# conv1 of the first pair in fp32, a new sequence of loads and splits, and the last group's layer by pairs of batches

## The edit

In the rows stage: conv1 of pair 0 becomes one fp32 product of x and the scaled weight for each half of the depth, in place of three split products, so x of pair 0 is never split; the split of the weight is moved behind the first pair; the unsplit weight now lies over the buffers of x's parts. The order of loads changes, and six of them are issued by ScalarE's queue. The batch-norm scale and shift rows are broadcast by two products of 256 columns in place of four of 128, into two banks. VectorE's and ScalarE's splits of taps, weight and transforms are interleaved anew. Two of ten warm-up products are dropped. In each group's step, the node rows are normed ahead of x's low part on VectorE. For the last group, the results of the group before it are written by ScalarE in two halves, the support and row norms go by pairs of batch entries, and its results are stored in halves. The core of the diff (names of new semaphores, tile sizes and the counts of the output stores are left out):

```diff
@@ -49,15 +49,17 @@
...
 SE_ROWS = 2 * 32 + SE
+SCALED = 5
+SHIFT_ROWS = 9
 CONV1_SPLIT = 11
-TAPS_SPLIT = 13
-SETUP = 15
+SETUP = 13
+TAPS_SPLIT = 15
...
 W_OUT = D + SE_COLS
-WARM_UP = 10
+WARM_UP = 8
@@ -177,11 +179,11 @@
         return ctx.enter_context(nc.semaphore("tr_" + name))
-    w_at = upper.free[0][0]
     w = [sb(f"conv1_{part}", [P, KT, W_OUT], F32R) for part in ("low", "high")][::-1]
-    w_raw = over("conv1_raw", w_at, [P, KT, W_OUT], F32)
     x = [sb(f"x_{i}", [P, KT, 2 * P]) for i in range(2)]
+    x_at = upper.free[0][0]
     xp = [[sb(f"x_{part}_{i}", [P, KT, 2 * P], F32R) for part in ("high", "low")] for i in range(2)]
+    w_raw = over("conv1_raw", x_at, [P, KT, W_OUT], F32)
@@ -204,7 +206,7 @@
...
     c_banks, f_banks, t_banks = banks
-    b_bank = c_banks[2]
+    scale_rows, shift_rows = c_banks[2][:, 0:D], f_banks[0][:, 0:D]
@@ -270,8 +272,10 @@
...
         def load_x(q):
-            if q >= 2:
-                sp.wait_ge(s_xl, q - 1)
+            if q == 2:
+                sp.wait_ge(s_c, 2)
+            elif q > 2:
+                sp.wait_ge(s_xl, q - 2)
@@ -283,16 +287,9 @@
...
                              taps[:, groups(q)[part[0]]:groups(q)[part[-1]] + 1]).then_inc(s_taps[q % 2][n], 16)
-        sp.dma_start(tdft[:], tap_dft).then_inc(s_tdft, 16)
         sp.dma_start(taps_in[0][:, 0:OFIRST], taps[:, 0:OFIRST]).then_inc(s_taps_first, 16)
-        sp.dma_start(bn[:, 0:4], bn1).then_inc(s_bn_in, 16)
-        sp.dma_start(ident[:], identity).then_inc(s_ident, 16)
+        sp.dma_start(taps_in[0][:, OFIRST:], taps[:, OFIRST:OSTEP]).then_inc(s_taps[0][0], 16)
         sp.dma_start(w_raw[:, :, 0:D], conv1_wT).then_inc(s_w_in, 16)
-        sp.wait_ge(s_pool, 5)
-        sp.dma_start(w_raw[:, :, D:D + SE], w_seT.rearrange("(k p) m -> p k m", p=P)[:, :, 0:SE]).then_inc(s_w_in, 16)
-        for row in (0, 32):
-            sp.dma_start(se_raw[row:row + 1, 0:SE], se_bias[0:SE].rearrange("s o -> o s")).then_inc(s_se_in, 16)
-        sp.dma_start(taps_in[0][:, OFIRST:], taps[:, OFIRST:OSTEP]).then_inc(s_taps[0][0], 16)
@@ -323,9 +320,9 @@
...
                                    ALU.subtract).then_inc(s_il, 1)
-        for q in range(PAIRS):
-            pool.wait_ge(s_xh, q + 1)
+        for q in range(1, PAIRS):
+            pool.wait_ge(s_xh, q)
@@ -333,7 +330,9 @@
...
             act.wait_ge(s_x[q % 2], 16 * (q // 2 + 1))
-            if q >= 2:
+            if q == 2:
+                act.wait_ge(s_w, CONV1_SPLIT)
+            elif q > 2:
@@ -346,23 +345,31 @@
...
                 act.wait_ge(s_c, b + 1)
+                if q == 1:
+                    act.wait_ge(s_w, TAPS_SPLIT)
...
                 act.activation(hp[q % 2][0][:, b % 2, :], c_banks[b % 3][:, 0:D], ACT.Relu).then_inc(s_hh, 1)
-        taps_high(groups(0)[:OFIRST])
-        x_high(0)
-        taps_high(groups(0)[OFIRST:])
+        act.dma_start(bn[:, 0:4], bn1).then_inc(s_bn_in, 16)
+        act.dma_start(tdft[:], tap_dft).then_inc(s_tdft, 16)
+        act.dma_start(ident[:], identity).then_inc(s_ident, 16)
+        act.wait_ge(s_pool, 5)
+        act.dma_start(w_raw[:, :, D:D + SE], w_seT.rearrange("(k p) m -> p k m", p=P)[:, :, 0:SE]).then_inc(s_w_in, 16)
+        for row in (0, 32):
+            act.dma_start(se_raw[row:row + 1, 0:SE], se_bias[0:SE].rearrange("s o -> o s")).then_inc(s_se_in, 16)
+        taps_high(groups(0))
+        h_high(0)
+        taps_high(groups(1)[:1])
         x_high(1)
-        h_high(0)
+        taps_high(groups(1)[1:OFIRST + 1])
+        x_high(2)
+        taps_high(groups(1)[OFIRST + 1:])
         for q in range(PAIRS):
-            if q + 2 < PAIRS:
+            if 0 < q < PAIRS - 2:
...
                 turns = tap_turns(q + 1)
-                if q == 0:
-                    taps_high(groups(1))
@@ -385,33 +392,29 @@
...
         dve.wait_ge(s_ident, 16)
-        dve.wait_ge(s_bn, 5)
         for n in range(2):
+            dve.wait_ge(s_bn, 3 + 2 * n)
...
                 dve.tensor_scalar(diag[:, at:at + P], ident[:], bn[:, n, k:k + 1], None, ALU.mult).then_inc(s_diag, 1)
-        taps_low(groups(0)[:OFIRST])
+        taps_low(groups(0)[:1])
+        dve.wait_ge(s_w_in, 32)
         dve.wait_ge(s_bc, 1)
-        dve.tensor_copy(bias[:, 0:D], b_bank[:, D:2 * D]).then_inc(s_w, 1)
+        for k in range(KT):
+            dve.tensor_tensor(w_raw[:, k, 0:D], w_raw[:, k, 0:D], scale_rows, ALU.mult).then_inc(s_w, 1)
+        taps_low(groups(0)[1:OFIRST])
+        dve.wait_ge(s_bc, 2)
         dve.wait_ge(s_se_in, 32)
+        dve.tensor_copy(bias[:, 0:D], shift_rows).then_inc(s_w, 1)
         dve.tensor_copy(bias[:, D:W_OUT], se_raw[:]).then_inc(s_w, 1)
-        dve.wait_ge(s_w, 5)
-        dve.tensor_tensor(bias[32:64, 0:D], b_bank[32:64, D:2 * D], bias[32:64, 0:D].bitcast(F32), ALU.subtract).then_inc(s_w, 1)
+        dve.wait_ge(s_w, SCALED + 2)
+        dve.tensor_tensor(bias[32:64, 0:D], shift_rows[32:64, :], bias[32:64, 0:D].bitcast(F32), ALU.subtract).then_inc(s_w, 1)
         dve.tensor_tensor(bias[32:64, D:W_OUT], se_raw[32:64, :], bias[32:64, D:W_OUT].bitcast(F32), ALU.subtract).then_inc(s_w, 1)
-        dve.wait_ge(s_w_in, 32)
-        for k in range(KT):
-            dve.tensor_tensor(w_raw[:, k, 0:D], w_raw[:, k, 0:D], b_bank[:, 0:D], ALU.mult).then_inc(s_w, 1)
-        dve.wait_ge(s_w, 7 + KT)
-        chain = rounded_parts(dve, (s_w, 7 + KT), w[0][:], w[1][:], w_raw[:])
+        taps_low(groups(0)[OFIRST:])
+        chain = rounded_parts(dve, (s_w, SHIFT_ROWS), w[0][:], w[1][:], w_raw[:])
         assert chain[1] == CONV1_SPLIT
-        dve.wait_ge(s_tdft, 16)
-        chain = rounded_parts(dve, chain, tdft_parts[0][:], tdft_parts[1][:], tdft[:])
-        assert chain[1] == TAPS_SPLIT
-        dve.wait_ge(s_dft, 16)
-        chain = rounded_parts(dve, chain, dft[0][:], dft[1][:], dft_raw[:])
-        assert chain[1] == SETUP
@@ -430,12 +433,19 @@
...
                                          hp[q % 2][0][:, b % 2, :].bitcast(F32), ALU.max, ALU.subtract).then_inc(s_hl, 1)
-        taps_low(groups(0)[OFIRST:])
         h_low(0)
-        taps_low(groups(1))
+        taps_low(groups(1)[:OFIRST])
+        dve.wait_ge(s_dft, 16)
+        chain = rounded_parts(dve, chain, dft[0][:], dft[1][:], dft_raw[:])
+        assert chain[1] == SETUP
+        chain = rounded_parts(dve, chain, tdft_parts[0][:], tdft_parts[1][:], tdft[:])
+        assert chain[1] == TAPS_SPLIT
+        taps_low(groups(1)[OFIRST:-1])
+        taps_in_high(2, 0)
+        taps_low(groups(1)[-1:])
+        taps_in_high(2, 1)
+        dve.wait_ge(s_w, TAPS_SPLIT)
         h_low(1)
-        for n in range(len(OCHUNKS)):
-            taps_in_high(2, n)
@@ -452,16 +462,22 @@
...
             i = q % 2
-            pe.wait_ge(s_xl, q + 1)
+            if q == 0:
+                pe.wait_ge(s_x[0], 16)
+                pe.wait_ge(s_w, SCALED)
+            else:
+                pe.wait_ge(s_xl, q)
+                pe.wait_ge(s_w, CONV1_SPLIT)
+            terms = [(xp[i][0], w[0]), (xp[i][0], w[1]), (xp[i][1], w[0])] if q else [(x[0], w_raw)]
...
                 to = c_banks[(2 * q + b) % 3][:, 0:W_OUT]
-                n = 0
-                for l, r in ((0, 0), (0, 1), (1, 0)):
+                for n, (l, r) in enumerate(terms):
                     for k in range(KT):
-                        nc.tensor.matmul(to, xp[i][l][:, k, b * P:(b + 1) * P], w[r][:, k, :], start=n == 0, stop=False)
-                        n += 1
+                        nc.tensor.matmul(to, l[:, k, b * P:(b + 1) * P], r[:, k, :], start=n == k == 0, stop=False)
+                if q == 0:
+                    pe.wait_ge(s_w, SHIFT_ROWS)
@@ -499,18 +515,16 @@
...
         for _ in range(WARM_UP):
-            nc.tensor.matmul(b_bank[:, 0:P], all_ones[:], all_ones[:], start=True, stop=True)
+            nc.tensor.matmul(scale_rows[:, 0:P], all_ones[:], all_ones[:], start=True, stop=True)
...
         taps_of(0, groups(0)[:OFIRST])
-        pe.wait_ge(s_diag, 2 * KT)
-        for n in range(2 * KT):
-            mm = nc.tensor.matmul(b_bank[:, n * P:(n + 1) * P], all_ones[:], diag[:, n * P:(n + 1) * P], start=True, stop=True)
-        mm.then_inc(s_bc, 1)
+        for n, to in enumerate((scale_rows, shift_rows)):
+            pe.wait_ge(s_diag, KT * (n + 1))
+            nc.tensor.matmul(to, all_ones[:], diag[:, n * D:(n + 1) * D], start=True, stop=True).then_inc(s_bc, 1)
...
         taps_of(0, groups(0)[OFIRST:])
-        pe.wait_ge(s_w, CONV1_SPLIT)
@@ -831,12 +845,12 @@
...
                         else:
-                            sp.wait_ge(S["res"], GB * (g - 1))
+                            sp.wait_ge(S["res"], GB * (g - 2) + batches.stop)
...
             steps(step)
-            sp.wait_ge(s_out, 16 * (GROUPS + 2))
+            sp.wait_ge(s_out, 16 * (GROUPS + 3))
@@ -1082,8 +1096,6 @@
...
                         act.activation(up[0][:, k, cut], u[:, k, cut], ACT.Copy).then_inc(S["u_high"], 1)
```

(73 more changed lines are left out.)

## The computation

```python
def gnn0(x, ...):                                  # x: (128, 128, 256), here xc = x transposed
    h = relu(bn1(conv1d(xc, conv1_w)))             # one tap: a 256x256 product
    h = bn2(conv1d(h, conv2_w, pad=8))             # 17 taps
    x_conv = relu(h + xc)
    s = x @ w_se.T + b_se                          # 3 columns
    A = exp(-squared_distances(s))
    x_nmp = A @ relu(x @ w_msg.T + b_msg)
    gi = concat(x_conv, x_nmp) @ w_ih.T + b_ih ;  gh = x @ w_hh.T + b_hh
    r = sigmoid(gi_r + gh_r) ; z = sigmoid(gi_z + gh_z) ; n = tanh(gi_n + r * gh_n)
    return (1 - z) * n + z * x
x = layernorm(x + gnn0(x, ...))
x = layernorm(x + adj @ (x @ L1_weight) + L1_bias)
```

## Where the time went without the edit

| what | before |
|---|---|
| median of 3 runs | 276.41 us |
| profiled execution, its time | 276.36 us |
| its span on the slowest core (core 0) | 274.6 us (8 cores: 271.3 to 274.6) |
| busy share: TensorE, VectorE, ScalarE, GpSimd | 95%, 72%, 54%, 32% |
| granted TensorE clock, core 0, as a mean | 0.998 |
| TensorE busy in 0 to 28 us | 21.98 us, of which the ten warm-up products 4.63 us |
| TensorE busy in 28 to 60 us | 32.00 us |
| TensorE busy in 260 to 275 us | 7.79 us |
| conv1 of one batch entry (six split products and the bias row), start to start | 0.94 us (14.44 to 15.38 us) |

### Profiler output for the unedited kernel

How to read it: one execution, slowest core, us unless ns; L and a number is a source line. 1 busy time by engine, 2 the same in 40 slices (tenths; PEclk the granted TensorE clock), 3 DMA queues, 4 the chain that set the end, 5 groups by cost and what they waited for, 6 DMA issues and landing times.

```text
span 274.6 us, 4249 instructions; the slowest of 8 cores (271.3 to 274.6 us)
## 1 busy us (share of the span) xinstructions
PE 261.2 (95%) x1520; PEld 228.7 (83%) x1520; DVE 198.8 (72%) x440; ACT 148.2 (54%) x266; POOL 86.7 (32%) x95
## 2 busy tenths in 40 slices
PE   7778999999999999999999999999999999999972
PEld 7677999998888888887888888888888888888971
DVE  0785777765356856955875878786979959998884
ACT  1445878776437843636756444647243753333363
POOL 1344677711476626010000026100083100390420
PEclk9999999999999999999999999999999999999999
DMA  6885355101877634266310041120400300003202
GB/s 126 225 177 132 75 162 158 51 0 29 250 250 230 192 104 159 85 179 167 103 55 0 0 153 50 31 75 2 134 19 2 115 0 0 4 1 115 79 0 76
DMA packets 18697, 25.84 MB, mean 94 GB/s; under 512 B 2036, under 2 KB 11892, under 8 KB 18676
## 3 DMA queue, kind: packets, MB, share of 16 engines
q1 hardware_dynamic: 18532, 25.44, 32.4%
q10 hardware_dynamic: 144, 0.13, 0.1%
HBM read 19.27 MB, written 6.29 MB: 93 GB/s over the span
## 4 chain that ended last, share of the span: by engine, by line
PE 72%; DVE 9%; DMA 8%; ACT 4%; issue 2%; SPq 2%; POOL 1%; DVEq 0%; ACTq 0%; POOLq 0%
PE gl_gate L1557 25%; PE gl_work L1557 14%; PE gl_gate L1579 10%; PE gl_work L482 5%; DMA tr_x<-xT 4%; PE gl_work L496 4%; PE gl_work L1579 3%; PE gl_gate L482 2%; DMA gl_spectra_in<-products_f 2%; PE gl_gate L463 2%; DMA x<-xT 2%; PE gl_work L1653 1%; PE gl_work L463 1%; DMA products_f<-yf_out 1%; PE gl_work L1666 1%
## 5 line engine op out<-in xcount | busy, mean ns | idle before, releaser
L922 POOL TENSOR_TENSOR gl_rstd<-gl_moments,gl_eps 128x4 f32<-128x4 f32 x3 | 1.7, 557 | 81.9 <-DVE gl_moments L1410 81.9
L753 POOL TENSOR_TENSOR hf_low<-spectra,hf_high 128x512 fp32r<-128x512 f32 x14 | 19.3, 1384 | 21.7 <-ACT hf_high L943 21.6
L323 POOL TENSOR_TENSOR tr_taps_low<-tr_taps,tr_taps_high 128x512 fp32r<-128x512 f32 (+1 forms) x11 | 17.1, 1558 | 13.8 <-DVE tr_taps_high L423 13.8
L379 DVE TENSOR_TENSOR taps_spectrum_low<-gl_work,taps_spectrum_high 128x448 fp32r<-128x448 f32 x24 | 14.9, 622 | 6.1 <-ACT taps_spectrum_high L343 6.0
L943 ACT ACTIVATE hf_high<-spectra 128x512 fp32r<-128x512 f32 x14 | 8.8, 631 | 17.5 <-PE gl_gate L1579 17.4
L1557 PE MATMUL gl_gate<-x_high,w_hh_high 128*128 128x512 f32 (+1 forms) x46 | 17.9, 389 | 0.0
L1557 PE MATMUL gl_gate<-gl_nmp_high,w_ih_high 128*128 128x512 f32 (+1 forms) x46 | 17.8, 386 | 0.0
L1557 PE MATMUL gl_gate<-x_low,w_hh_high 128*128 128x512 f32 (+1 forms) x46 | 17.6, 382 | 0.0
L1557 PE MATMUL gl_gate<-x_high,w_hh_low 128*128 128x512 f32 (+1 forms) x46 | 17.5, 381 | 0.0
L1557 PE MATMUL gl_gate<-gl_nmp_high,w_ih_low 128*128 128x512 f32 (+1 forms) x46 | 17.5, 380 | 0.0
L1557 PE MATMUL gl_gate<-gl_nmp_low,w_ih_high 128*128 128x512 f32 (+1 forms) x46 | 17.5, 380 | 0.0
(11 more groups left out here) (338 smaller groups left out, 890.4 us busy)
## 6 DMA issues: line engine op xcount, KB each, us to landing
products_f<-yf_out SPq DMA_DIRECT2D x16, 256.0 KB, 2.4
gl_spectra_in<-products_f SPq DMA_DIRECT2D x6, 512.0 KB, 4.0
tr_taps<-taps SPq DMA_DIRECT2D x7, 384.0 KB, 4.7
tr_taps<-taps SPq DMA_DIRECT2D x8, 256.0 KB, 3.7
tr_x<-xT SPq DMA_DIRECT2D x8, 256.0 KB, 4.4
x<-xT SPq DMA_DIRECT2D x4, 512.0 KB, 4.7
w_ih_raw<-w_ihT SPq DMA_DIRECT2D x4, 384.0 KB, 3.4
out<-gl_res SPq DMA_DIRECT2D x3, 512.0 KB, 3.0
```

What stands on the lines that cost most here:

```text
L323: pool.tensor_tensor(taps_low_in[q % 2][:, cut], taps_in[q % 2][:, cut], taps_high_in[:, cut].bitcast(F32), ALU.subtract).then_inc(s_il, 1)
L379: dve.tensor_tensor(weights_of(1, g), transformed(g), weights_of(0, g).bitcast(F32), ALU.subtract).then_inc(s_tl, 1)
L753: engine.tensor_tensor(hf[f % 2][1], spectra[:, :, 2 * f:2 * f + 2, :], hf[f % 2][0].bitcast(F32), ALU.subtract).then_inc(done, 1)
```

## Expected

The prediction took TensorE to bound the kernel and summed 276.4 - 3.1 (rows stage) - 1.1 (end) = 272.2 us, range 270.6 to 274.4.

## Measured

New time over old: 0.9941, so faster.

The changed kernel takes 0.9941 of the time before (95% interval 0.9920 to 0.9963), from runs of 274.65, 274.93 and 275.12 us against 276.31 to 277.04 us. By that ratio it takes about 274.8 us, 1.6 us less, where 4.2 us less was forecast. Its other two runs (306.5 and 307.0 us), in which the four cores of one die had a granted clock of 0.81 to 0.88, and the few like them of the other kernels are left out of every comparison.

What follows compares the result with a forecast made beforehand.

Steps and rivals of the forecast that it cites:

- TensorE bounds, so time won before 28 us is kept: Whole kernel: TensorE busy from 28 to about 260 us, so only time won before 28 or behind 256 us counts.
- The waits for splits go away: Start, TensorE: waits of 1.8 us for the weight's split, 0.7 for a tap bank, 1.3 for low taps; 3.8 us.
- What remains at the start is x's landing, so conv1 starts at about 11 us: First pair's conv1: x lands at 11.33 us, its load is issued earlier, so conv1 starts about 11 instead of 14.44 us.
- fp32 costs 1.15 us an entry in place of 0.94: First pair's conv1: fp32 products with bias take about 1.15 us an entry instead of 0.94, costing 0.4 us for the pair.
- The taps of pair 2 come 3.5 us earlier, 3.1 net: Rows stage: VectorE offers pair 2's taps some 3.5 us earlier; 3.1 us net gain taken for the stage.
- The end gives 1.1 us: Last group: results leaving VectorE free about 0.9 us on the chain, the 1.12 us wait shrinks; 1.1 us counted.
- The middle groups give nothing: Middle groups: putting node rows ahead of x's low part on VectorE counts nothing.
- The other side: the loads and not the splits set the start, 277.5 us: Start: x and pair 1's taps land no earlier, middle groups are delayed, fp32 is dearer: 277.5 us; slower given 0.04.

Runs made afterwards that it cites:

- the end's part alone: Kernel before with only the layers' part of the change (node rows ahead, last group by pairs, split result stores), rows stage as before: 275.3 us, ratio 0.9970.

## Looking back

### Why the prediction was right in its direction and wrong in its size

The main cause: the change puts the load of the tap transform's matrix, with which TensorE's first useful product begins, second on ScalarE's queue, and it lands 4.6 to 6.8 us after its issue instead of 2.0 to 3.2. TensorE stands idle for 3.2 us on the slowest core and then works at half its rate for the first groups, which eats the gain of the rows stage (conv1 and the tap transforms, up to about 26 us): 3.1 us were forecast there and 0.76 us came, as a mean of the cores. At the end 1.1 us were forecast and 1.15 us came. With that load alone put back at the head of SyncE's queue the kernel took 272.6 us against about 274.8 with the change as it was made, and 276.4 before.

- **TensorE bounds, so time won before 28 us is kept.** Right for the change: the long middle, from pair 2's taps to the last group's first row turn, took 232.54 us before and 232.66 after. It is not wholly so for larger gains: with the matrix put back the middle took 233.26, and 0.6 of 1.9 us was given back. Waits of 0.2 to 0.4 us for VectorE on four of the eight cores are a part of it; the rest stays open.
- **The waits for splits go away.** Right: 1.8 us for the weight's split and 0.7 us for a tap bank are gone from the list. Of the 1.3 us for the low part of pair 2's taps 1.0 us stayed.
- **What remains at the start is x's landing, so conv1 starts at about 11 us.** This is the step that failed. In the changed kernel no product waits for x; conv1 started at 13.48 us as a mean and 15.31 us on the slowest core, because the first taps did not start at 5.53 but at 6.99 us (8.07 on the slowest), and slowly. With the matrix put back, conv1 started at 11.52 us, near the forecast but not by its mechanism: no product waited for x there either, and on six of eight cores the step ahead waited for the weight's load. That nearness is luck. The forecast looked at x's load alone and put the small loads' move to a second queue at nothing.
- **fp32 costs 1.15 us an entry in place of 0.94.** The price was even lower: 0.99 us from one entry to the next (15.31 to 16.30 us). The 0.92 us that it was scaled from is the time to the end of the two products; the next group starts 0.76 us after the first.
- **The taps of pair 2 come 3.5 us earlier, 3.1 net.** They came 0.76 us earlier as a mean and not at all on the slowest core. With the matrix put back it was 2.70 us. A part of the rest is VectorE: in that kernel, on seven of eight cores, one of its four instructions that split the two transforms took 1.36 to 1.51 us beside GpSimd's subtraction of x. On the slowest core it was the low part of the row transform, 1.50 us where 0.42 us sufficed in the kernel before, and it stands on the chain that leads to pair 2's taps.
- **The end gives 1.1 us,** 0.9 of it from the results that leave VectorE ahead of the last group's blend, the rest from the shorter wait for the low supports. Right in sum: 1.15 us, the same on all cores within 0.1. With the end's part alone the kernel took 275.3 us, 0.9970 of the time before. On the slowest cores the two parts were 0.7 us (from the first row turn to the second 2.38 us before, 1.65 after) and 0.8 us (that wait: 1.12 us before, 0.35 after), and 0.3 us was lost behind them.
- **The middle groups give nothing.** Right, within 0.12 us.
- **The other side: the loads and not the splits set the start, 277.5 us.** Right only in that a load set the start. It was a small one, not x or pair 1's taps, the middle groups were not delayed, and the kernel did not get slower.

The slow rate by itself was priced with 16 warm-up products in place of 8: with the matrix still late, the kernel took 273.1 us. Idle time and slow rate are worth 1.6 and 1.7 us as means of the cores (the first product of taps at 6.99 us against 5.40 with the matrix put back; 17.73 us from it to pair 2's taps against 16.02 with 16 warm-up products), but they do not add: with the matrix back in front, two more warm-up products changed the ratio from 0.9869 to 0.9867, and on all eight cores the weight's load was then waited for.

### What to carry to other kernels

When loads are spread over two queues, ask first which load the first product needs, and leave that one at the head of the queue that it had; here even a load of 112 KB, and one of 4 KB, was late in second place while hundreds of KB were under way on the other queue. Let warm-up products last until the first operands really land, on the slowest core, or the first useful products can pay the slow rate; it helps only as long as nothing else is waited for next. Before counting on the removal of a wait, check what the new order does to every step ahead of it.

### What the runs showed of the hardware

Behind the first place, ScalarE's queue was slow. These are the loads of the changed kernel on core 7 (KB, us from issue to landing), from the list of DMA issues; they were issued in the order norm (tr_bn), matrix, identity, w_seT:

```profile
tr_tap_dft<-tap_dft ACTq DMA_DIRECT2D x1, 112.0 KB, 6.8
tr_identity<-identity ACTq DMA_DIRECT2D x1, 64.0 KB, 6.6
...
tr_bn<-bn ACTq DMA_DIRECT2D x1, 4.0 KB, 3.4
tr_conv_raw<-w_seT ACTq DMA_DIRECT2D x1, 3.0 KB, 7.6
```

The kernel before had the matrix at the head of SyncE's queue (core 0):

```profile
tr_tap_dft<-tap_dft SPq DMA_DIRECT2D x1, 112.0 KB, 2.2
```

Three kilobytes in fourth place took 7.6 us, while SyncE's queue had issued 896 KB of taps and weight by 2.4 us. The Trainium skill, in "DMA: Bandwidth & Descriptors", section "Issuing engines are not separate DMA queues", says that loads of all issuing engines run on the same 16 DMA engines and interleave, so that a second engine saves only the time to issue. The traces agree in that the two queues are not independent: with the matrix moved back to SyncE's queue, ScalarE's identity matrix landed after 3.6 to 5.1 us instead of 4.9 to 6.6, and the weight on SyncE's queue after 6.1 to 7.1 us instead of 5.5 to 6.7. They add that a place on the second queue can cost more than it saves: the matrix took 2.0 to 3.2 us at the head of SyncE's queue in the kernel before, 3.4 to 4.5 us at the head of ScalarE's, and 4.6 to 6.8 us in second place there. How much of that is the place and how much the traffic on the other queue, no run separates.

The eight cores of one execution had different clocks at the start. In the changed kernel the warm-up products ran at the slow rate to their end (on core 3 nearly to their end): their records come 0.21 us apart, where on every core the last ones of the kernel with 16 such products come 0.11 us apart. On cores 1, 4 and 7 the first groups of taps were slow at once (1.65 or 1.66 us from start to start in place of 0.76), and the records of the clock begin only at 9.96, 12.74 and 13.14 us, just where the products become fast; up to there the column reads 1.00 for want of a record. On cores 0, 2, 3 and 5 the first group was fast (0.86 us to the next), but after idle times of 1.9 to 3.0 us the clock was granted at 0.50 from a moment between 7.5 and 8.8 us on, and the following products were slow. On core 6, after 1.4 us of idle time, it stayed at 1.00 and no group was slow. So the time that the engine had stood idle does not decide it alone: core 1 waited only 1.0 us and was slow. The Trainium skill, in "TensorE: Matmul & The Clock Gate", section "Part 1: The HAM clock gate", describes a clock of 1.2 GHz at rest and 2.4 GHz after sustained activity, and warns that the trace's events of it are unreliable. The two levels agree with these rows, and so does the warning: on three cores the column reads 1.00 while the products run at half rate.

GpSimd held VectorE up in the new sequence. In the timeline of the changed kernel, core 7:

```profile
21.40 1.33 POOL L326 TENSOR_TENSOR tr_x_low<-tr_x,tr_x_high 128x512 fp32r<-128x512 f32 x1 [0.61 <-ACT tr_x_high L337]
21.62 1.37 DVE L76 TENSOR_TENSOR tr_tap_dft_low<-tr_tap_dft,tr_tap_dft_high 128x224 fp32r<-128x224 f32 x1
...
24.59 1.83 POOL L320 TENSOR_TENSOR tr_taps_low<-tr_taps,tr_taps_high 128x768 fp32r<-128x768 f32 x1 [1.87 <-DVE tr_taps_high L426]
...
24.97 1.74 DVE L426 CAST tr_taps_high<-tr_taps 128x512 fp32r<-128x512 f32 x1
```

Both of VectorE's instructions end just after GpSimd's does. With the matrix put back it is the row transform's low part on that kernel's slowest core, and in the kernel before, with GpSimd idle, both low parts were short (core 4 of the one, then core 0 of the other):

```profile
17.17 2.68 POOL L327 TENSOR_TENSOR tr_x_low<-tr_x,tr_x_high 128x512 fp32r<-128x512 f32 x2 [11.46 <-ACT tr_x_high L338]
18.63 1.50 DVE L76 TENSOR_TENSOR tr_row_dft_low<-tr_row_dft_raw,tr_row_dft_high 128x256 fp32r<-128x256 f32 x1
...
14.61 0.39 DVE L74 TENSOR_TENSOR tr_tap_dft_low<-tr_tap_dft,tr_tap_dft_high 128x224 fp32r<-128x224 f32 x1
15.24 0.42 DVE L74 TENSOR_TENSOR tr_row_dft_low<-tr_row_dft_raw,tr_row_dft_high 128x256 fp32r<-128x256 f32 x1
```

"SBUF — State Buffer" of the Trainium skill, section "SBUF: two separate sides", calls the port pair of the two an exclusive lock, held for a whole instruction; the rows agree. The change did not remove such meetings but moved them: before, on core 0, the weight's copy of 1.55 us met GpSimd at 12.1 us, and in the changed kernel that copy takes 0.42 us on every core.
